# Gate and up products of a two-layer block: integer weights kept as integers, activations split in two float32r parts on GpSimd

## The chip, the cores and the metric

The kernel runs on one core of a Trainium2 chip. The metric is the device time of one execution in microseconds (us), as the median of several runs. The engines are named as in the profile: PE is the matrix engine, with its weight loads shown apart as PEld; DVE is VectorE, ACT is ScalarE, POOL is GpSimd and SP is the sync engine, which issues the DMAs here. Each engine runs its own instructions in the order in which they are written and waits on semaphores for the others.

## What is computed

The input is x of shape (8, 512, 128) in float32: 8 batches of 512 tokens with 128 features. It goes through an attention layer A, a feed-forward block, an attention layer B (causal, with rotary embedding) and the same feed-forward block again. Each is added to what went in, and each sees its input after a layer norm. The part that the change touches is the feed-forward block:

```python
def _L0_ffn_ref(x, w_gate, w_up, w_down):
    SCALE = 1.0 / 127.0
    wg = w_gate.astype(x.dtype) * SCALE      # (384, 128) int32, values -127 to 127
    wu = w_up.astype(x.dtype) * SCALE        # (384, 128) int32
    wd = w_down.astype(x.dtype) * SCALE      # (128, 384) int32
    gate = jnp.einsum('bsd,hd->bsh', x, wg)
    up = jnp.einsum('bsd,hd->bsh', x, wu)
    h = jax.nn.silu(gate) * up
    return jnp.einsum('bsh,dh->bsd', h, wd)

x = x + attn_a(layernorm(x)); x = x + ffn(layernorm(x))
x = x + attn_b(layernorm(x)); x = x + ffn(layernorm(x))
```

## The kernel before, in words

The work is cut into 16 jobs: jobs 0 to 7 are the batches in layer A, jobs 8 to 15 the same batches in layer B. One job is one pass of `body(turn)` on every engine, here called a turn. A turn does the attention of its own batch in 16 quads, `u` = 0 to 15. Quad `u` belongs to head group `g = u // 4` and key block `kb = u % 4`, and has four heads.

In each quad PE does, in this order: two products `scores_t` (L549; keys times queries, four heads as two pairs of which each fills half of the rows of the array), the products `scores` of a group two groups ahead (L530; only for the row maxima), `weigh_values` for the quad before (L568; float32, probabilities times values), then the slot `step(turn, u, 0)`, then two more `scores_t` and two more `scores`, and the slot `step(turn, u, 1)`. ACT turns each `scores_t` result into probabilities (`exp`, L690); there are only two banks `ps_t`, so the product for head j waits for the exponential of head j - 2. DVE takes the maxima of the `scores` banks (`maxima`, L837), one instruction for each pair of heads. In layer B the key or query ranges are cut by causality, to 512, 384, 256 and 128 columns by `kb`, and small mask products (L554, L536) are added.

The two slots of a quad hold everything else that PE does, by hand-written tables: `TAIL` places the rest of the job before (its output projection, the middle norm and the feed-forward block), `FRONT_A` and `FRONT_B` the projections of batches to come. In `TAIL` the slots are `out_proj` (5, 1), `norm_mid` (7, 1), `gate0` (8, 1), `up0` (9, 1), `gate1` (10, 1), `up1` (11, 1), `gate2` (12, 1), `up2` (13, 1), and the down projection in three pieces at (14, 1), (15, 0) and (15, 1). All steps share one PSUM bank, `ps_step`: each waits on `step_read` until the one before has been read out. The transposed norm of the tail goes from `ps_step` to `normed_t["mid"]` by an ACT copy (L638). A gate product is followed by `tanh` on ACT (L673) and by `gate` on DVE (L819), an up product by `up` on DVE (L824); the down products take the result as `hidden`.

`project_hidden` (L468) is one float32 matmul of a 128x128 weight slice against the 512 token columns; the profile shows it as two records (x2). There are six in each of the 16 tails. Tails of jobs 0 to 13 sit in turns 1 to 14. Turn 15 uses `TAIL_IN_LAST`, with `gate0`, `up0`, `gate1` and `up1` in the quads and `gate2`, `up2` and `down` behind them. The tail of job 15 comes last and has nothing beside it: there the six products go to six banks.

The turns differ in what they carry. Turns 2 to 5 of layer A carry both fronts and a tail; turns 6 to 9 carry `FRONT_B` and a tail; turns 10 to 14 carry a tail alone. POOL does the norms' arithmetic (L945, L952, L958), the rotary products of layer B (`rope_1`, `rope_2`, L985 to L994), the copies of values into `vaug` (L974), parts of the splits (L978, L999, L1006, L1009) and the scaling of the attention output (L1017). Its place in the turn is written by the quad number too: `norm_1("mid")` at quad 6, `norm_2("mid")` at quad 7 with `split_maxima` behind it, `rope_1` at quad 8, `copy_values` and `rope_2` at quad 9.

Between two turns there is a chain that no table shortens: the last weighing of a job, ACT's copy of it (`copy_o`), DMAs that gather sums and heads, reciprocals, a DMA through memory that spreads them, `scale_attn` on POOL, then `out_proj`, the middle norm and its transpose. In the source the last of it is at quad 7 of the next turn.

## Time and profile before

| what | value |
|---|---|
| median of 3 runs | 978.26 us (976.59 to 978.4) |
| the profiled execution | 976.05 us, of which the span is 974.3 us |
| PE busy | 855.1 us, 88% of the span, 7232 matmul records |
| DVE busy | 669.6 us, 69% |
| ACT busy | 601.6 us, 62% |
| POOL busy | 276.8 us, 28% |
| granted clock of PE, mean over the span | 0.94 |

The span is the time from the first to the last instruction on the engines; 1.75 us of the profiled execution lie around it. The page of the profile lists the share that each engine was busy. Matmuls overlap in the array, so a busy PE is not a PE at its peak. The clock column says which part of full speed PE was granted in a stretch. The timeline gives each run of instructions with its start and length, and in brackets how long the engine was idle before and what ended the wait.

### The profile page before, as it was taken

To read this page: it belongs to the slowest core of one execution; us is meant where nothing else is said; L and a number is where in the kernel's file an instruction comes from. 1 tells how busy PE (TensorE), PEld (TensorE's weight loads), DVE (VectorE), ACT (ScalarE), POOL (GpSimd) and SP (SyncE) were. 2 spreads that over 40 slices of the span, in tenths; PEclk is the share of its full clock that TensorE was granted. 3 is DMA by queue.
4 is the path that set the end of the run, shared out by engine and by line. 5 is a ranking of instruction groups with operands and counts; after the bars stand their busy time and mean duration, and the time that the engine had idled before them with its cause. 6 is when DMAs were issued, how large, how long until landed. Compare 5 with 4: busy or idle time off the path is not lost.

```text
span 974.3 us, 21872 instructions
## 1 busy us (share of the span) xinstructions
PE 855.1 (88%) x7232; PEld 349.9 (36%) x7232; DVE 669.6 (69%) x1024; ACT 601.6 (62%) x1290; POOL 276.8 (28%) x371
## 2 busy tenths in 40 slices
PE   2697899999999999899898979979899998989875
PEld 1221122323233332222244444434445354545333
DVE  4687788888887897878866656646666566656413
ACT  1167777777777777777786745635555555655540
POOL 3321231544436345252442525220201111020200
PEclk9579999999999999999999989969989898989897
DMA  5914141235444244424215141421202121112000
GB/s 137 216 37 105 42 99 40 70 70 114 96 93 112 48 97 98 89 51 95 59 29 113 41 109 31 113 53 25 77 24 62 37 62 39 46 39 51 20 20 22
DMA packets 66582, 67.72 MB, mean 70 GB/s; under 512 B 17376, under 2 KB 49120, under 8 KB 66528
## 3 DMA queue, kind: packets, MB, share of 16 engines
q1 hardware_dynamic: 66528, 67.02, 28.8%
q8 instruction: 32, 0.52, 0.2%
q14 instruction: 22, 0.18, 0.1%
HBM read 33.69 MB, written 27.79 MB: 63 GB/s over the span
## 4 chain that ended last, share of the span: by engine, by line
PE 65%; issue 15%; ACT 5%; SPq 5%; DVE 4%; POOL 2%; DMA 2%; POOLq 0%; ACTq 0%; DVEq 0%
PE ps_o L568 18%; PE ps_t L549 14%; PE ps_step L470 9%; PE ps_s L530 6%; PE ps_step L477 4%; PE ps_step L442 3%; ACT probs L690 3%; DVE shift_words L837 2%; PE ps_step L437 2%; PE ps_s L536 2%; PE ps_step L448 2%; PE ps_t L554 2%; SPq L336 1%; SPq L353 1%; SPq L374 1%
## 5 line engine op out<-in xcount | busy, mean ns | idle before, releaser
L837 DVE TENSOR_REDUCE shift_words<-ps_s 128x2 f32<-128x1024 f32 (+3 forms) x512 | 516.1, 1021 | 170.1 <-PE ps_s L536 111.8
L690 ACT ACTIVATE probs<-ps_t 128x512 f32<-128x512 f32 (+3 forms) x1024 | 485.1, 520 | 198.3 <-PE ps_t L554 111.7
L549 PE MATMUL ps_t<-qr,kr 51*128 51x512 bf16 (+3 forms) x1024 | 238.5, 358 | 50.0 <-ACT probs L690 39.3
L568 PE MATMUL ps_o<-probs,vaug 128*32 128x512 f32 (+3 forms) x2048 | 239.6, 541 | 0.5 <-ACT probs L690 0.5
L530 PE MATMUL ps_s<-kr,qr 48*128 48x512 bf16 (+3 forms) x1024 | 215.3, 355 | 12.9 <-DVE shift_words L837 10.6
L549 PEld LDWEIGHTS ps_t<-qr,kr 51*128 51x128 bf16 x1024 | 67.2, 93 | 310.8 <-ACT probs L690 253.2
L1006 POOL TENSOR_TENSOR shift_words<-shift_words 128x16 f32<-128x16 f32 x64 | 13.8, 215 | 298.2 <-DVE shift_words L837 298.2
L554 PE MATMUL ps_t<-halves_b 64*128 64x128 bf16 (+1 forms) x1024 | 86.3, 209 | 0.0
L536 PE MATMUL ps_s<-halves_b 64*128 64x128 bf16 (+1 forms) x1024 | 80.3, 207 | 0.0
L554 PEld LDWEIGHTS ps_t<-halves_b 64*128 64x128 bf16 x1024 | 65.9, 99 | 17.6 <-issue 5.8
L536 PEld LDWEIGHTS ps_s<-halves_b 64*128 64x128 bf16 x1024 | 61.8, 98 | 15.4 <-issue 4.0
L530 PEld LDWEIGHTS ps_s<-kr,qr 48*128 48x128 bf16 x1024 | 58.2, 95 | 22.5 <-DVE shift_words L837 17.1
L819 DVE SCALAR_TENSOR_TENSOR gate_act<-tanh_g,ps_step 128x512 f32<-128x512 f32 x45 | 30.9, 688 | 47.8 <-ACT tanh_g L673 47.8
L568 PEld LDWEIGHTS ps_o<-probs,vaug 128*32 128x32 f32 x2048 | 40.9, 109 | 60.2 <-issue 40.8
L470 PE MATMUL ps_step<-normed_t_mid,wg 128*128 128x512 f32 x90 | 55.9, 706 | 2.2 <-DVE v_all L805 2.1
L477 PE MATMUL ps_step<-wd,hidden 128*128 128x128 f32 x384 | 54.5, 287 | 2.2 <-DVE hidden L824 2.2
L477 PEld LDWEIGHTS ps_step<-wd,hidden 128*128 128x128 f32 x384 | 46.2, 191 | 18.7 <-issue 11.3
L470 PE MATMUL ps_step<-normed_t_mid,wu 128*128 128x512 f32 x90 | 51.1, 650 | 1.4 <-DVE gate_act L819 1.4
L669 ACT COPY shift_rows<-ps_step 48x128 bf16<-48x128 bf16 x64 | 16.5, 258 | 51.4 <-PE ps_step L457 51.1
L945 POOL TENSOR_TENSOR rstd_mid<-var_eps_mid,minus_half 128x4 f32<-128x4 f32 x16 | 16.1, 1008 | 109.5 <-DVE var_eps_mid L777 109.5
L824 DVE TENSOR_TENSOR hidden<-ps_step,gate_act 128x512 f32<-128x512 f32 x45 | 30.9, 688 | 15.1 <-PE ps_step L470 13.6
L681 ACT COPY o_raw<-ps_o 128x512 f32<-128x512 f32 x64 | 37.1, 580 | 0.5 <-PE ps_o L568 0.5
(107 smaller groups left out, 685.1 us busy)
## 6 DMA issues: line engine op xcount, KB each, us to landing
parts_a<-qk_parts_A SPq DMA_DIRECT2D x56, 128.0 KB, 2.5
parts_b<-qk_parts_B SPq DMA_DIRECT2D x56, 128.0 KB, 2.5
qr<-parts_a SPq DMA_DIRECT2D x64, 96.0 KB, 2.6
kr<-parts_a SPq DMA_DIRECT2D x64, 96.0 KB, 2.7
qr<-parts_b SPq DMA_DIRECT2D x64, 96.0 KB, 2.5
kr<-parts_b SPq DMA_DIRECT2D x64, 96.0 KB, 2.5
o_cols<-o_raw SPq DMA_DIRECT2D x256, 16.0 KB
recip_cols<-recip SPq DMA_DIRECT2D x16, 256.0 KB, 3.6
```

The lines of the kernel that those rows point to most:

```text
L470: nc.tensor.matmul(bank, w[:, 128 * hb:128 * hb + 128], normed_t["mid"][:, :], start=True, stop=True).then_inc(step_written, 1)
L477: mm = nc.tensor.matmul(ps_step[:, 128 * i:128 * i + 128], hidden[:, hb, 128 * i:128 * i + 128], wd[:, 128 * hb:128 * hb + 128], start=hb ...
L530: mm = nc.tensor.matmul(bank[:, r, 0:keys], qr[part, g, pair, 128 * qt:128 * qt + 128], kr[part, g, pair, 0:keys], start=True, stop=layer ...
L536: mm = nc.tensor.matmul(bank[:, r, keys - 128 + first:keys], halves_b[part, EYE, half, :], halves_b[part, MASK_S, half, first:128], start= ...
L549: mm = nc.tensor.matmul(bank[:, q0:T], kr[part, g, pair, 128 * kb:128 * kb + 128], qr[part, g, pair, q0:T], start=True, stop=layer == LA)
L554: mm = nc.tensor.matmul(bank[:, q0:q0 + last], halves_b[part, EYE, half, :], halves_b[part, MASK_T, half, 0:last], start=False, stop=half ...
L568: mm = nc.tensor.matmul(ps_o[OROW * n:OROW * n + OROW, q0:T], vaug[:, g, kb, n, :], probs[:, kb % 2, j, q0:T], start=kb == 0, stop=kb == T ...
L681: nc.scalar.copy(o_raw[:, g % 2, :], ps_o[:, :]).then_inc(o_copied, 1)
L690: nc.scalar.activation(probs[:, kb % 2, j, q0:T], ps_t[j % 2][:, q0:T], ACT.Exp, scale=1.0 if layer == LA else float(DH) ** -0.5).then_inc ...
L819: nc.vector.scalar_tensor_tensor(out=gate_act[:, :], in0=tanh_g[:, :], scalar=1.0, in1=bank, op0=ALU.add, op1=ALU.mult).then_inc(step_read, 1)
L824: nc.vector.tensor_tensor(hidden[:, hb, :], bank, gate_act[:, :], ALU.mult).then_inc(step_read, 1)
L837: nc.vector.tensor_reduce(shift_words[:, g % 2, first:first + stride + 1:stride], ps_s[pair][:, :, 0:keys], AX.X, ALU.max, negate=True).th ...
```

## The change

`wg` and `wu` become float32r tiles that hold the integers themselves. The factor 1/127 of both goes elsewhere: into the scale of `tanh` for the gate, and into `wd`, which now carries the cube. A new tile `mid_parts` holds two float32r parts of the transposed middle norm: the norm rounded to float32r, and what is left of it. The new function `split_mid` makes them on POOL: it waits until ACT has copied the norm, casts, waits for its own cast, and subtracts. It stands at quad 8 of every turn with a tail, ahead of `rope_1`, and once more at the very end. `project_hidden` waits for `mid_split` and does two matmuls into the same bank, one for each part, where one float32 matmul stood.

```diff
-        wg = sb("wg", [128, HB * 128])
-        wu = sb("wu", [128, HB * 128])
+        wg = sb("wg", [128, HB * 128], F32R)
+        wu = sb("wu", [128, HB * 128], F32R)
+        mid_parts = sb("mid_parts", [128, 2, T], F32R)
...
-            def project_hidden(w, hb, number, bank=ps_step[:, :]):
+            def project_hidden(w, hb, job, number, bank=ps_step[:, :]):
                 step_bank(number)
-                nc.tensor.matmul(bank, w[:, 128 * hb:128 * hb + 128], normed_t["mid"][:, :],
-                                 start=True, stop=True).then_inc(step_written, 1)
+                pe.wait_ge(mid_split, 2 * job)
+                for part in range(2):
+                    mm = nc.tensor.matmul(bank, w[:, 128 * hb:128 * hb + 128], mid_parts[:, part, :],
+                                          start=part == 0, stop=part == 1)
+                mm.then_inc(step_written, 1)
...
-                nc.scalar.activation(tanh_g[:, :], bank, ACT.Tanh, scale=0.5).then_inc(tanh_done, 1)
+                nc.scalar.activation(tanh_g[:, :], bank, ACT.Tanh, scale=0.5 * WSCALE).then_inc(tanh_done, 1)
...
-            for dst, src, scale in ((wg, w_int[0], WSCALE), (wu, w_int[1], WSCALE), (wd, w_int[2], 0.5 * WSCALE)):
+            for dst, src, scale in ((wg, w_int[0], 1.0), (wu, w_int[1], 1.0), (wd, w_int[2], 0.5 * WSCALE ** 3)):
...
+            def split_mid(job, norm_mid):
+
+                before = 2 * (job - 1)
+                pool.wait_ge(step_read, norm_mid + 1)
+                pool.sem_inc(mid_seen, 1)
+                nc.gpsimd.tensor_copy(mid_parts[:, 0, :], normed_t["mid"][:, :]).then_inc(mid_split, 1)
+                pool.wait_ge(mid_split, before + 1)
+                nc.gpsimd.tensor_tensor(mid_parts[:, 1, :], normed_t["mid"][:, :], mid_parts[:, 0, :].bitcast(F32),
+                                        ALU.subtract).then_inc(mid_split, 1)
...
                         elif u == 7:
                             norm_2("mid", turn.job)
+                        elif u == 8:
+                            split_mid(turn.job, turn.number("norm_mid"))
...
             inverse_deviation("mid", JOBS)
+            split_mid(JOBS, LastTail().number("norm_mid"))
```

POOL at quads 7 and 8 of a looped turn of layer A, before. `normed_mid` is the middle norm, `shift_words` the maxima that `split_maxima` splits, `by_cos` and `by_sin` the rotary products:

```order
L958 TENSOR_TENSOR normed_mid<-centred_mid,rstd_mid 128x512
L1005 ISA
L1006 TENSOR_TENSOR shift_words<-shift_words 128x2x8
L1008 ISA
L1009 TENSOR_TENSOR shift_words<-shift_words 128x2x8
L983 REGISTER_ALU
L985 TENSOR_TENSOR by_cos<-qk_raw,cosines 128x1024
L987 TENSOR_TENSOR by_sin<-qk_raw,sines 128x1024
```

The same place of the changed kernel (its lines are numbered 17 higher from there on):

```order
L965 TENSOR_TENSOR normed_mid<-centred_mid,rstd_mid 128x512
L1022 ISA
L1023 TENSOR_TENSOR shift_words<-shift_words 128x2x8
L1025 ISA
L1026 TENSOR_TENSOR shift_words<-shift_words 128x2x8
L972 REGISTER_ALU
L974 CAST mid_parts<-normed_t_mid 128x512
L975 REGISTER_ALU
L976 TENSOR_TENSOR mid_parts<-normed_t_mid,mid_parts 128x512
L1000 REGISTER_ALU
L1002 TENSOR_TENSOR by_cos<-qk_raw,cosines 128x1024
L1004 TENSOR_TENSOR by_sin<-qk_raw,sines 128x1024
```

The cast and the subtraction now stand between the split of the maxima and the rotary products. Where a turn has no rotary products, the copy of values at quad 9 is what comes behind them.

PE at the end of quad 8 and the start of quad 9 of the same turn, before, with the semaphores that each instruction waits for. `ps_t` takes `scores_t`, `ps_s` takes `scores`, `ps_step` the step:

```order
L549 MATMUL ps_t<-qr,kr 128x512 [waits exp_done]
L530 MATMUL ps_s<-kr,qr 128x512 [waits max_done]
L530 MATMUL ps_s<-kr,qr 128x512
L431 REGISTER_ALU
L470 MATMUL ps_step<-normed_t_mid,wg 128x512 [waits step_read]
L544 ISA
L549 MATMUL ps_t<-qr,kr 128x512 [waits exp_done] x2
```

The same place of the changed kernel:

```order
L556 MATMUL ps_t<-qr,kr 128x512 [waits exp_done]
L537 MATMUL ps_s<-kr,qr 128x512 [waits max_done]
L537 MATMUL ps_s<-kr,qr 128x512
L435 REGISTER_ALU
L474 REGISTER_ALU [waits step_read]
L476 MATMUL ps_step<-mid_parts,wg 128x512 [waits mid_split]
L476 MATMUL ps_step<-mid_parts,wg 128x512
L551 ISA
L556 MATMUL ps_t<-qr,kr 128x512 [waits exp_done] x2
```

Nothing has moved on PE: one matmul has become two, and the first also waits for POOL.

## Rows read from the trace of the kernel before

**Rows 1.** The page, part 1: busy time, share and instructions of each engine.
```profile
PE 855.1 (88%) x7232; PEld 349.9 (36%) x7232; DVE 669.6 (69%) x1024; ACT 601.6 (62%) x1290; POOL 276.8 (28%) x371
```
**Rows 2.** Windows: busy time of each engine in a stretch, granted clock, DMA share, GB/s.
```profile
84.00:94.00 10.00, 7.72 (x49) 1.52 (x49) 7.41 (x7) 7.24 (x14) 0.00 (x0) 1.00 0.40 92
...
732.40:784.60 52.20, 47.49 (x568) 24.66 (x564) 32.77 (x52) 29.78 (x76) 7.10 (x16) 0.93 0.19 47
```
**Rows 3.** Groups by line and shape: busy us, mean ns of one, idle before and releaser.
```profile
L837 DVE TENSOR_REDUCE shift_words<-ps_s 128x2 f32<-128x1024 f32 x320 | 385.3, 1221 | 103.4 <-PE ps_s L530 51.1 <-PE ps_s L536 46.8 <-DVE x_all L810 4.1
...
L470 PE MATMUL ps_step<-normed_t_mid,wg 128*128 128x512 f32 x90 | 55.9, 706 | 2.2 <-DVE v_all L805 2.1
...
L819 DVE SCALAR_TENSOR_TENSOR gate_act<-tanh_g,ps_step 128x512 f32<-128x512 f32 x45 | 30.9, 688 | 47.8 <-ACT tanh_g L673 47.8
```
**Rows 4.** Timeline of PE in turn 3, layer A, quads 9 to 11: start, length.
```profile
259.00 1.13 PE L470 MATMUL ps_step<-normed_t_mid,wu 128*128 128x512 f32 x2
260.06 0.39 PE L549 MATMUL ps_t<-qr,kr 51*128 51x512 bf16 x2
...
263.36 0.39 PE L549 MATMUL ps_t<-qr,kr 51*128 51x512 bf16 x2
```
**Rows 5.** Timeline of PE in turn 0, layer A, two quads without a step product.
```profile
86.09 0.39 PE L549 MATMUL ps_t<-qr,kr 51*128 51x512 bf16 x2
...
89.18 0.23 PE L457 MATMUL ps_step<-identb,shift_words 128*128 128x128 bf16 x1
89.35 0.39 PE L549 MATMUL ps_t<-qr,kr 51*128 51x512 bf16 x2
```
**Rows 6.** The chain of waits in turn 3: start, us on the chain, what.
```profile
263.74 0.22 PE ps_s L530 x2
```
**Rows 7.** Timeline of PE, layer B: quads 2 to 4 (turn 12), 10 to 12 (turn 14).
```profile
741.40 0.28 PE L549 MATMUL ps_t<-qr,kr 51*128 51x256 bf16 x1 [0.32 <-ACT probs L690]
...
743.90 0.23 PE L549 MATMUL ps_t<-qr,kr 51*128 51x128 bf16 x1 [0.27 <-ACT probs L690]
...
745.82 0.56 PE L549 MATMUL ps_t<-qr,kr 51*128 51x512 bf16 x2 [0.21 <-ACT probs L690]
...
873.21 0.29 PE L549 MATMUL ps_t<-qr,kr 51*128 51x256 bf16 x2
...
876.22 0.24 PE L549 MATMUL ps_t<-qr,kr 51*128 51x128 bf16 x2
...
878.77 0.40 PE L549 MATMUL ps_t<-qr,kr 51*128 51x512 bf16 x2
```
**Rows 8.** Window behind the middle norm of turn 11, and the first gate product of turn 14.
```profile
708.00:712.00 4.00, 4.00 (x28) 1.46 (x22) 2.45 (x2) 2.30 (x5) 0.29 (x1) 0.50 0.01 1
...
866.66 2.08 PE L470 MATMUL ps_step<-normed_t_mid,wg 128*128 128x512 f32 x2
```
**Rows 9.** Groups by line and shape, POOL.
```profile
L1017 POOL TENSOR_TENSOR attn_t<-o_cols,recip_cols 128x512 f32<-128x512 f32 x15 | 19.1, 1272 | 26.1 <-DMA recip_cols<-recip 26.1
...
L999 POOL TENSOR_TENSOR qk_rest_B<-qk_rot,qk_parts_B 128x1024 f32<-128x1024 f32 x8 | 17.1, 2134 | 55.3 <-ACT qk_parts_B L664 55.3
...
L974 POOL COPY vaug<-v_all 128x128 f32 x36 | 10.5, 290 | 28.0 <-PE ps_o L568 28.0
...
L1070 POOL MEMSET vaug<- 128x2048 f32 x1 | 1.8, 1809 | 0.0
```
**Rows 10.** Timeline: the copy of the middle norm and the first gate product, turns 8, 11, end.
```profile
539.62 0.58 ACT L638 COPY normed_t_mid<-ps_step 128x512 f32<-128x512 f32 x1 [0.40 <-PE ps_step L437]
...
542.52 1.12 PE L470 MATMUL ps_step<-normed_t_mid,wg 128*128 128x512 f32 x2
...
706.94 0.58 ACT L638 COPY normed_t_mid<-ps_step 128x512 f32<-128x512 f32 x1 [3.32 <-PE ps_step L437]
...
710.06 2.07 PE L470 MATMUL ps_step<-normed_t_mid,wg 128*128 128x512 f32 x2
...
958.51 2.07 PE L470 MATMUL ps_s<-normed_t_mid,wg 128*128 128x512 f32 x2 [0.68 <-ACT normed_t_mid L638]
```

More of the change, by code:

```diff
@@ L28 @@
 I32 = mybir.dt.int32
+F32R = mybir.dt.float32r
 ACT = mybir.ActivationFunctionType
@@ L288, in hybrid_block_kernel @@
         tanh_done = sem("tanh_done")
+        mid_split = sem("mid_split")
+        mid_seen = sem("mid_seen")
         out_stored = sem("out_stored")
@@ L510, in step @@
                 elif name.startswith("gate"):
-                    project_hidden(wg, int(name[-1]), number)
+                    project_hidden(wg, int(name[-1]), turn.job, number)
                 elif name.startswith("up"):
-                    project_hidden(wu, int(name[-1]), number)
+                    project_hidden(wu, int(name[-1]), turn.job, number)
                 elif name.startswith("shift"):
@@ L627, in _ @@
                 elif name.startswith("gate"):
-                    project_hidden(wg, int(name[-1]), last.number("gate0"), gate_banks[int(name[-1])])
+                    project_hidden(wg, int(name[-1]), JOBS, last.number("gate0"), gate_banks[int(name[-1])])
                 else:
-                    project_hidden(wu, int(name[-1]), last.number("gate0"), up_banks[int(name[-1])])
+                    project_hidden(wu, int(name[-1]), JOBS, last.number("gate0"), up_banks[int(name[-1])])
         @block.scalar
```

## The prediction, made before the changed kernel ran

> **What bounds the kernel now.** I read the engine totals first [rows 1]. PE is busy 88% of the span, DVE 69%, ACT 62%, POOL 28%, so PE is the first candidate, but an average over 16 turns hides different limits. I then read the stretch of one layer B turn [rows 2]: PE 47.49 of 52.20 us, with a granted clock of 0.93. Then I compared, in each layer, a quad that holds a float32 product with one that holds none, because that shows what such a product costs where it stands, and not only how long it runs.
>
> In layer A a product quad takes 263.36 - 260.06 = 3.30 us [rows 4]. Two starts of the same half quad in turn 0, with no product between them, lie 89.35 - 86.09 = 3.26 us apart, of which 0.17 is a small transpose [rows 5]: 3.09 us bare. The product occupies PE for 260.06 - 259.00 = 1.06 us, but the quad is only about 0.2 us longer for it. The rest lies in time in which PE would have waited for exponentials, since each `scores_t` needs the bank that ACT is reading. DVE has its own floor there: two maxima of 1.221 and one gate or up instruction of 0.688 make 3.13 us a quad [rows 3]. So in layer A three limits lie within 0.2 us.
>
> In layer B there is more to win. Quad 10 takes 876.22 - 873.21 = 3.01 us with a gate product, quad 2, of the same width, 743.90 - 741.40 = 2.50 without. Quad 11 takes 878.77 - 876.22 = 2.55, quad 3 takes 745.82 - 743.90 = 1.92 [rows 7]. The bare quads also show PE waiting 0.2 to 0.3 us for ACT, which the product quads don't. From turn 10 on PE also stalls ahead of the middle norm; behind it the granted clock is 0.50, that is 1.2 GHz instead of 2.4, and a gate product takes 2.0 us instead of 1.06 [rows 8].
>
> **The product itself.** A float32 product is four passes over 512 columns. A pass at full clock is 0.22 us by the nearest row that shows 512 columns once, the bf16 pair on the chain of waits [rows 6]. Then 1.06 = 4 x 0.22 + 0.18, the last being weight load and start. If a float32r part is one pass of the same length, the product becomes 2 x 0.22 + 0.18 = 0.62 us and PE is given 0.44 us. No row shows a float32r matmul, so its price is bounded: from below by the bf16 pass, 0.22; from above by half the float32 product, 0.53, the length of one of its two records' worth of work. At the upper end nothing is saved. I take the lower end, since the float32 product agrees with four such passes. At half clock the same working gives 1.72 + 0.35 = 2.07 before and 0.86 + 0.35 = 1.21 after, a gain of 0.86.
>
> **What of the 0.44 us reaches the end.** (a) Layer A tails, turns 1 to 7: a product quad can fall from 3.30 us to no less than 3.09 (the bare quad) or 3.13 (DVE). I take 0.15 for each product, with 0.05 and 0.44 as bounds: 6 x 0.15 = 0.9 us a turn, 7 turns, **6.3 us**. (b) Turns 8 and 9, layer B at full clock: quad 11 could give the whole 0.44 (its margin is 0.63), quad 10 has a margin of 0.51, less the transpose of 0.17 that stands in it and not in quad 2, so 0.34; at quads 8, 12 and their likes ACT also has a `tanh` and the copy of the attention output, and I count little. Mean 0.30: 1.8 us a turn, **3.6 us**. (c) Turns 10 to 14: the first gate product at half clock gives 0.86, the five others 0.34 each, 1.7; together 2.56, less the wait of the next part, 0.15, makes 2.4 us a turn, **12.0 us**. (d) Turn 15 has four products ahead of its last weighing: 0.86 + 3 x 0.4, **2.0 us**. Its other two lie beside the DMA chain and give nothing.
>
> **The split on POOL.** It adds a cast and a subtraction of 512 columns. The subtraction with two full operands is the 1.27 us of the attention scaling [rows 9]. The cast is not shown. A copy of 128 columns takes 0.29 and a memset of 2048 takes 1.81, about 0.8 ns a column with some 0.19 of start [rows 9]; for 512 columns that is 0.60. The upper bound is a second two-operand instruction, 1.27. I take 0.60, so the split lasts 0.60 + 1.27 + 0.1 for the wait in between, about 2.0 us. The Trainium skill (GPSIMD Engine Reference, section 3.1) gives 769 ns for a tight loop over 512 elements on this engine, and says that elementwise work belongs on VectorE. An estimate from that page makes the cast some 0.17 us dearer, which in eight turns without slack would take 1.4 us off the gain; no row here shows such a copy.
>
> Is it on the path? In turn 8 ACT's copy ends at 540.20 and the gate product starts at 542.52: 2.3 us, slack 0.3 [rows 10]. In turn 11 the copy ends at 707.52 and the product starts at 710.06: 2.5 us, slack 0.5 [rows 10]; other turns without a front have somewhat less, hence the 0.15 above. In turns 2 to 5 the value projection and its read-out stand in between, and there is more room. So PE is covered, by 0.3 to 0.5 us. If that cover goes (the cast at 1.27), turns 8 to 15 lose about 0.3 us each, 2.4 us.
>
> What is queued behind the split on POOL: the rotary products in turns 2 to 9, which now begin about 2.0 us later (2.6 in turn 8, where POOL would otherwise not have waited for ACT). ACT's cast at quad 11 waits for them, and POOL in turn waits for that cast: 55.3 us in 8 turns, 6.9 each, 1.05 of them the cast itself [rows 9]. That leaves several us in the mean, so I cost it at nothing. The copy of values at quad 9 also comes later; it feeds a group three ahead. SP issues nothing for the split. PE has one register instruction and a wait more at a product; both pass while the array works.
>
> **The last tail.** Here nothing hides the split: the first gate product began right behind the ACT copy, at 958.51 [rows 10], and will begin about 2.0 us later. Against that, at half clock, the first product is 0.86 shorter, and the following ones no longer hold up `tanh` and DVE. I take the sum as **0**, with 2 us to either side.
>
> **The sum.** 6.3 + 3.6 + 12.0 + 2.0 + 0 = 23.9 us. The profiled execution took 976.05, which gives 952.2. The median of the three runs lies 2.2 above it and the lowest 0.5 above; I add 1.3 and forecast **953.5 us**.
>
> **The rivals.**
> (1) *PE is the bound everywhere.* Then each full-clock product gives 0.44. Turns 1 to 7: 42 x 0.44 = 18.5; turns 8 and 9: 5.3; turns 10 to 14: 5 x 3.06 = 15.3; turn 15: 2.2. That is 41 us, **936**. For it: the chain of waits goes through PE alone in turn 3. Against it: the bare quads [rows 5, 7]. Chance 0.12.
> (2) *The loops of ACT and DVE hold nearly all of it.* Only the first gate products at half clock pay (6 x 0.86 = 5.2) and about 0.06 for each of the 76 others (4.6), and with a clock that stays low longer this is all: 10 us, **967**. For it: rows 5 and the DVE floor. Against it: the margins in rows 7. Chance 0.26.
> (3) *A shorter product lets the clock fall.* PE would be busy for less of each turn. At 1.2 GHz the new product costs 1.21 us, more than the old one at full clock, and the other array work of its quad doubles too; at an estimated 1 us for each of six quads in seven turns that is 42 us against a gain of 24: **994**. Against it: in turn 0 PE was busy 7.72 of 10 us and kept a clock of 1.00 [rows 2]. Chance 0.02. The Trainium skill (TensorE: Matmul & The Clock Gate, HAM oscillation) says that gaps between bursts bring the clock down; by that rule layer A would lose the clock only if it got longer gaps than turn 0 has, and the row of turn 0 is as the rule has it.
> (4) *Slower: a float32r part is no cheaper than half a float32 product.* Place: PE at L476, at 0.53 us a part or more. Then a product stays at 1.06, nothing comes in, and what the split adds is left: about 2.0 us in the last tail and 0.15 to 0.3 in the eight turns before, together some 4 us on the median of 978.3: **982**. It decides from 0.53 us a part upwards. If both parts also showed their own weight load of 0.18, each product would be 0.36 longer and the time some 1000. Against it: the four equal passes. Chance 0.07.
> (5) *The same within 0.2%*: between (2) and (4), parts of about 0.45 us each. Chance 0.05.
>
> **How the numbers follow.** The forecast's own case, 945 to 962, has 0.48. With (1) at 0.12, (2) at 0.26, (3) at 0.02, (4) at 0.07 and (5) at 0.05 that is 1. Faster by over 0.2% (about what a measurement of this kernel can tell from no change) are the forecast, (1) and (2), 0.86; the same is (5), 0.05; slower are (3) and (4), 0.09. The range from 940 to 970 takes in the forecast, most of (2) and the upper edge of (1), and leaves out about 0.18.
>
> **What would show it.** In the profile after, L476 should show two records a product, each about 0.2 us of array time, and the next `scores_t` some 0.6 us behind the product's start; product quads should be 3.1 to 3.2 us in layer A, 2.6 (quad 10) and 2.1 (quad 11) in layer B. The cast should be near 0.6 and the subtraction near 1.27. The wait at the first gate product for `mid_split` should be under 0.3 us in turns 8 to 15 and 2 us at the end. The forecast is wrong if product quads of layer A fall below 3.05 us or don't fall at all, if parts take over 0.3 us, or if the granted clock falls in layer A.

## The result

The changed kernel took 967.57 us (median, 964.82 to 968.54), the kernel before 978.09 us (976.59 to 978.4) on the same chip. The ratio is 0.9894 [0.9874, 0.9913]: the change gains 10.5 us. The forecast was 953.5 us, a gain of 24.8, with a range of 940 to 970. The sign and the range held, the size did not: the time lies almost on that of the second rival, 967.

The profiled execution of the changed kernel took 968.52 us, of which the span is 966.7 us. First the engine totals and the granted clock in 40 slices:

```profile
PE 843.4 (87%) x7232; PEld 361.8 (37%) x7232; DVE 668.2 (69%) x1024; ACT 599.8 (62%) x1290; POOL 307.0 (32%) x403
...
PEclk9579999999999999999998998978989897979767
```

Against [rows 1], PE is busy only 11.7 us less, although 96 products that are each 0.44 us shorter would make some 42 us. The records of the products in the quads are indeed 36 us shorter together, but those of other matmuls grew: a record of several matmuls also counts the time in which the second waits for its bank, and more of the run was at the lower clock. POOL has the 32 instructions of the split, 30 us. The digits of the clock fall to 7 and 6 at the end; the mean is 0.92, where it was 0.94.

The groups of the new instructions (line, engine, operation, out<-in, count, then busy us and mean ns, then idle time ahead):

```profile
L476 PE MATMUL ps_step<-mid_parts,wg 128*128 128x512 f32 x90 | 36.2, 486 | 3.4 <-DVE v_all L812 2.4 <-POOL mid_parts L976 0.9
L974 POOL CAST mid_parts<-normed_t_mid 128x512 fp32r<-128x512 f32 x16 | 9.8, 611 | 13.8 <-ACT normed_t_mid L645 13.8
L976 POOL TENSOR_TENSOR mid_parts<-normed_t_mid,mid_parts 128x512 fp32r<-128x512 f32 x16 | 20.3, 1268 | 1.3
```

The mean record of a gate product fell from 706 [rows 3] to 486 ns. Cast and subtraction took 0.611 and 1.268 us; 0.60 and 1.27 had been forecast. The product itself shows in the timeline of PE, layer A, turn 3 (start, length, engine, line, operation):

```profile
259.74 0.73 PE L476 MATMUL ps_step<-mid_parts,wg 128*128 128x512 f32 x2
260.40 0.75 PE L556 MATMUL ps_t<-qr,kr 51*128 51x512 bf16 x2
...
261.30 1.06 PE L575 MATMUL ps_o<-probs,vaug 128*32 128x512 f32 x8
...
262.84 0.73 PE L476 MATMUL ps_step<-mid_parts,wu 128*128 128x512 f32 x2
```

The next `scores_t` starts 260.40 - 259.74 = 0.66 us behind the product, where 1.06 stood [rows 4] and 0.62 was forecast. The quad from this gate product (`gate1`) to the up product behind it takes 262.84 - 259.74 = 3.10 us. Between the same two products of the kernel before it was 265.62 - 262.30 = 3.32 us, 0.22 more:

```profile
262.30 1.13 PE L470 MATMUL ps_step<-normed_t_mid,wg 128*128 128x512 f32 x2
...
265.62 1.12 PE L470 MATMUL ps_step<-normed_t_mid,wu 128*128 128x512 f32 x2
```

But the `scores_t` pair in the second line shows 0.75 us where [rows 4] has 0.39: PE now waits in the middle of it for an exponential.

The last tail is the one place where the split has nothing beside it:

```profile
949.45 1.09 PE L441 MATMUL ps_step<-identf,normed_mid 128*128 128x128 f32 x4 [4.71 <-DVE normed_mid L790]
953.42 1.19 PE L476 MATMUL ps_s<-mid_parts,wg 128*128 128x512 f32 x2 [2.89 <-POOL mid_parts L976]
954.41 1.05 PE L476 MATMUL ps_s<-mid_parts,wu 128*128 128x512 f32 x2
...
960.29 0.38 PE L484 MATMUL ps_step<-wd,hidden 128*128 128x128 f32 x1 [1.41 <-DVE hidden L831]
```

From `norm_mid` to the first product it is 953.42 - 949.45 = 3.97 us, where it was 1.76 (the first product began at 958.51 [rows 10], `norm_mid` at 956.75 in the same trace). Against that, the products now follow 0.85 us apart at half clock behind the first, and the down projection comes 2.45 us sooner behind the first one (6.87 instead of 9.32). The two cancel, as the forecast said: 0 with 2 to either side, measured -0.23. They cancel only where the products run at half clock; with the clock held (e8b and e9 below) the last tail is 2.2 us longer with the change, 22.99 against 20.82.

### Where the time went, turn by turn

Both traces were cut at the start of each output projection, and within a turn at the first gate product and the first down piece. Differences in us, after less before, in the two profiled executions:

| stretch | forecast | from output projection to output projection | of this, first gate product to down |
|---|---|---|---|
| before turn 1 | 0 | -1.43 | |
| (a) turns 1 to 7 | -6.3 | +1.10 | -4.2 |
| (b) turns 8 and 9 | -3.6 | -3.00 | -2.9 |
| (c) turns 10 to 14 | -12.0 | -6.64 | -7.0 |
| (d) turn 15 | -2.0 | +2.66 | |
| last tail | 0 | -0.23 | |
| sum | -23.9 | -7.54 | |

In (a) two things stand against the gain of the products. In turn 5 PE waited for the shift rows:

```profile
409.58 0.46 PE L556 MATMUL ps_t<-qr,kr 51*128 51x512 bf16 x2 [2.52 <-DMA qr<-shift_rows]
```

In the trace of before this wait is 1.11 us. Turn 5 of the changed kernel took 59.87 us, 1.6 more than its turns 2 to 4, where before it took 57.89, 0.9 less. The traces of e1 and e3 below have a long wait too (1.95 and 2.25), those of e2, e4, e5 and e7 have 1.12 or less: it varies from run to run, and e1 has float32 products. And at the end of turn 7 the clock fell where it had not before. Two windows of the changed kernel (busy us of PE, PEld, DVE, ACT, POOL, then granted clock, DMA share, GB/s):

```profile
525.00:533.00 8.00, 7.67 (x55) 4.01 (x55) 3.79 (x5) 3.71 (x9) 2.49 (x3) 0.57 0.39 93
...
932.00:943.00 11.00, 7.76 (x28) 6.03 (x28) 2.85 (x5) 1.18 (x2) 0.00 (x0) 0.53 0.12 34
```

In the trace of before the granted clock of 525 to 533 is 1.00; e1, with float32 products, has a stretch of 6.8 us at half clock in the same place. The second window is turn 15. Added up from the granted clock in the trace, PE ran 118.5 us of the execution of before at 1.2 GHz and 152.8 us of the changed kernel's: ahead of turn 1 37.5 and 34.1, in turns 1 to 9 20.5 and 31.8, in turns 10 to 14 37.5 and 43.3, from turn 15 on 22.9 and 43.6. That made the clock the first suspect.

The profiled execution of the changed kernel is one of its slower ones (968.52 us), and that of before is faster than all of its timed ones (976.05); so the profiles differ by 7.5 us and the medians by 10.5.

### The profile page after: what moved, and what is told of

Read it like the earlier page. It is cut to its first block, busy times and chain, and to the rows that moved or that the text cites. A ratio compares the mean times of both kernels' runs of the same rounds, so it can differ in the third digit from the quotient of the medians.

```text
span 966.7 us, 22034 instructions
## 1 busy us (share of the span) xinstructions
PE 843.4 (87%) x7232; PEld 361.8 (37%) x7232; DVE 668.2 (69%) x1024; ACT 599.8 (62%) x1290; POOL 307.0 (32%) x403
## 4 chain that ended last, share of the span: by engine, by line
PE 65%; issue 14%; ACT 7%; DVE 5%; SPq 4%; POOL 3%; DMA 2%; POOLq 0%; ACTq 0%; DVEq 0%
PE ps_o L575 19%; PE ps_t L556 15%; PE ps_s L537 6%; PE ps_step L476 6%; PE ps_step L484 5%; ACT probs L697 3%; PE ps_step L446 3%; PE ps_step L441 2%; DVE shift_words L844 2%; PE ps_s L543 2%; PE ps_t L561 2%; ACT o_raw L688 2%; PE ps_step L452 2%; PE ps_step L468 1%; SPq L357 1%
## 5 line engine op out<-in xcount | busy, mean ns | idle before, releaser
L556 PE MATMUL ps_t<-qr,kr 51*128 51x512 bf16 (+3 forms) x1024 | 254.7, 361 | 52.0 <-ACT probs L697 39.5
L575 PE MATMUL ps_o<-probs,vaug 128*32 128x512 f32 (+3 forms) x2048 | 243.6, 549 | 0.5 <-ACT probs L697 0.5
L537 PE MATMUL ps_s<-kr,qr 48*128 48x512 bf16 (+3 forms) x1024 | 223.7, 359 | 12.4 <-DVE shift_words L844 9.7
L556 PEld LDWEIGHTS ps_t<-qr,kr 51*128 51x128 bf16 x1024 | 70.8, 93 | 290.2 <-ACT probs L697 225.2
L561 PE MATMUL ps_t<-halves_b 64*128 64x128 bf16 (+1 forms) x1024 | 90.7, 212 | 0.0
L543 PE MATMUL ps_s<-halves_b 64*128 64x128 bf16 (+1 forms) x1024 | 84.8, 210 | 0.0
L561 PEld LDWEIGHTS ps_t<-halves_b 64*128 64x128 bf16 x1024 | 69.1, 101 | 18.7 <-issue 7.2
L543 PEld LDWEIGHTS ps_s<-halves_b 64*128 64x128 bf16 x1024 | 65.0, 100 | 16.1 <-issue 5.2
L476 PE MATMUL ps_step<-mid_parts,wg 128*128 128x512 f32 x90 | 36.2, 486 | 3.4 <-DVE v_all L812 2.4
L817 DVE TENSOR_TENSOR x_all<-ps_step,x_all 128x512 f32 (+1 forms) x32 | 22.1, 691 | 23.9 <-PE ps_step L484 19.3
```

Of the source, the lines that this page charges most:

```text
L476: mm = nc.tensor.matmul(bank, w[:, 128 * hb:128 * hb + 128], mid_parts[:, part, :], start=part == 0, stop=part == 1)
L537: mm = nc.tensor.matmul(bank[:, r, 0:keys], qr[part, g, pair, 128 * qt:128 * qt + 128], kr[part, g, pair, 0:keys], start=True, stop=layer ...
L543: mm = nc.tensor.matmul(bank[:, r, keys - 128 + first:keys], halves_b[part, EYE, half, :], halves_b[part, MASK_S, half, first:128], start= ...
L556: mm = nc.tensor.matmul(bank[:, q0:T], kr[part, g, pair, 128 * kb:128 * kb + 128], qr[part, g, pair, q0:T], start=True, stop=layer == LA)
L561: mm = nc.tensor.matmul(bank[:, q0:q0 + last], halves_b[part, EYE, half, :], halves_b[part, MASK_T, half, 0:last], start=False, stop=half ...
L575: mm = nc.tensor.matmul(ps_o[OROW * n:OROW * n + OROW, q0:T], vaug[:, g, kb, n, :], probs[:, kb % 2, j, q0:T], start=kb == 0, stop=kb == T ...
```

## The experiments

Two theories stood at the start. **Theory 1**: PE is what counts, and the clock takes the gain back, because a PE with less to do runs longer at 1.2 GHz. **Theory 2**: PE's shorter products meet other limits (the exponentials of ACT, the maxima of DVE), and the gain was never there. Ratios are against the kernel before on the same chip, from all timed runs of both; they are not exactly the quotient of the two medians.

### e1_f32_and_split: the split without its use

```diff
                 pe.wait_ge(mid_split, 2 * job)
-                for part in range(2): ... mid_parts[:, part, :] ...
+                nc.tensor.matmul(bank, w[:, 128 * hb:128 * hb + 128].bitcast(F32), normed_t["mid"][:, :],
+                                 start=True, stop=True).then_inc(step_written, 1)
```

> The changed kernel with its gate and up products turned back into one float32 matmul each; the split on POOL, its place and the wait of the products for it stay. It prices the split and the wait alone. Theory 1 (the gain comes from the shorter products, the split is hidden in every turn but the last tail): the time of the kernel before plus the 2.2 us that the last tail waits, 979 to 981 us. Theory 2 (the split costs in every turn and ate part of the gain): more than 985 us.

Measured: 981.57 us, ratio 1.0031 [1.0003, 1.0059]. The median lies 0.6 above theory 1's range and well below the 985 of theory 2. The split and its wait cost 3 us (0.3 to 5.8). Most of it is seen in the last tail:

```profile
960.75 1.09 PE L441 MATMUL ps_step<-identf,normed_mid 128*128 128x128 f32 x4 [4.71 <-DVE normed_mid L788]
964.73 2.05 PE L475 MATMUL ps_s<-normed_t_mid,wg 128*128 128x512 f32 x2 [2.89 <-POOL mid_parts L974]
```

3.98 us instead of 1.76, so 2.2. Turn 1 adds 0.69 (`norm_mid` to gate product 2.83 before, 3.52 here and in the changed kernel), each turn 2 to 5 adds 0.08, and turn 15 adds 0.46 (3.52 before, 3.98 here and in the changed kernel). Turns 10 to 14 show no wait for the split. With the split paid, the cheaper products alone bring the ratio from 1.0031 to 0.9894, some 13 us.

### e2_first_part_only: one pass instead of two

```diff
-                for part in range(2):
-                    mm = nc.tensor.matmul(bank, w[...], mid_parts[:, part, :], start=part == 0, stop=part == 1)
+                nc.tensor.matmul(bank, w[...], mid_parts[:, 0, :], start=True, stop=True)
```

> The changed kernel with the second part left out of every gate and up product, so each is one pass of 512 columns; the part that the kernel leaves out is the remainder of the split activations. It prices PE time in the product slots. Theory 1 (layer A is held by ACT and DVE, layer B by PE): 0.22 us less for some 35 products of layer B, about 960 us. Theory 2 (nothing is held by PE any more after the change): no gain, 967 to 968 us. If PE were the bound everywhere: 96 x 0.22 less, 947 us.

Measured: 969.73 us, ratio 0.9918 [0.9888, 0.9948], near theory 2's 967 to 968 and not at 960. Taking another 96 passes away brought nothing. The same quad of turn 3, PE:

```profile
261.45 0.49 PE L475 MATMUL ps_step<-mid_parts,wg 128*128 128x512 f32 x1
261.99 0.87 PE L554 MATMUL ps_t<-qr,kr 51*128 51x512 bf16 x2
...
263.01 1.07 PE L573 MATMUL ps_o<-probs,vaug 128*32 128x512 f32 x8
```

The product is shorter and the `scores_t` pair behind it longer by as much: from the product to `weigh_values` it is 263.01 - 261.45 = 1.56 us, and 261.30 - 259.74 = 1.56 in the changed kernel. Turns 2 to 4 last 58.25 us in both, to 0.01. What PE waits for is on ACT, here in the changed kernel:

```profile
259.63 1.09 ACT L697 ACTIVATE probs<-ps_t 128x512 f32<-128x512 f32 x2
260.60 0.60 ACT L680 ACTIVATE tanh_g<-ps_step 128x512 f32<-128x512 f32 x1
261.07 1.11 ACT L697 ACTIVATE probs<-ps_t 128x512 f32<-128x512 f32 x2
262.72 1.09 ACT L697 ACTIVATE probs<-ps_t 128x512 f32<-128x512 f32 x2 [0.54 <-PE ps_t L556]
263.69 1.05 ACT L671 CAST qk_parts_B<-qk_rot 128x1024 bf16<-128x1024 f32 x1
264.63 1.78 ACT L697 ACTIVATE probs<-ps_t 128x512 f32<-128x512 f32 x3
266.31 0.58 ACT L688 COPY o_raw<-ps_o 128x512 f32<-128x512 f32 x1
```

The first two exponentials of the half quad end at 260.72, and the two banks `ps_t` come free only with them. The second matmul of that `scores_t` pair starts only at 260.77. A product ahead of the pair is free as long as it ends before that: this is a chain from `scores_t` to exponential and back. In layer A theory 2 holds. For layer B e2 leaves the question open, because its time at 1.2 GHz grew to 160 us.

### e5_parts_kept_busy and e6_before_kept_busy: the clock held up

Where PE stands idle ahead of a stretch at half clock, it now gets bf16 matmuls whose result nobody reads, into a bank that is free and is overwritten next. e5 is the changed kernel with these, e6 the kernel before.

```diff
+            def keep_busy(count, bank):
+                rows = halves_b[:, :, :, :].rearrange("p k f c -> p (k f c)")[:, 0:T]
+                for _ in range(count):
+                    nc.tensor.matmul(bank, identb[:, :], rows, start=True, stop=True)
+
             def transpose_norm(kind, count, number, bank=ps_step[:, :], fill=0):
                 step_bank(number)
+                keep_busy(fill, bank)      # 10 in turns 10 to 15, 20 in the last tail
...
+                keep_busy(...)             # 7 ahead of the last output projection; 4, 5, 8 ahead of
+                                           # quad 4 of turns 6, 8, 9; e5: 12 ahead of the last gate0
```

> The changed kernel with idle PE filled: bf16 matmuls into the free bank (each about 0.22 us, none of them read) ahead of the middle norm of turns 10 to 15 (10 each), ahead of quad 4 of turns 6, 8 and 9 (4, 5, 8), and in the last tail ahead of its output projection (7), its middle norm (20) and its first gate product (12). No work of the reference is changed. Theory 1 (a large part of the expected gain was lost to stretches at 1.2 GHz, which were 34 us longer in the trace after than before): the half-clock stretches behind the filled waits go away, the time falls by 10 to 25 us, to 943 to 958. Theory 2 (the clock doesn't matter, since the chain of DMAs and POOL between two turns sets the time): 967 +- 2.

> The kernel before the change with the same idle PE filled in the same places (without the fill for the split, which it doesn't have). Theory 1: it gains from the clock too, some 10 to 18 us, to 960 to 968, and the difference between it and the changed kernel with the same fill is the gain of the change at an even clock, some 13 to 17 us, more than the 10.5 that the change brought. Theory 2: 978 +- 2.

Measured: e5 950.27 us, ratio 0.9702 [0.9661, 0.9742], as theory 1 expected. e6 957.72 us, ratio 0.9778 [0.974, 0.9816]; here theory 1 missed, in the time (960 to 968) and in the difference to e5. The time at 1.2 GHz fell to 87 and 78 us. The clock is worth some 17 to 20 us to both kernels alike, and with these fillings the change gains 7.5 us, not 13 to 17. The clock was not held equally, though: the mean granted clock of the timed runs is 0.961 in e5 and 0.969 in e6. Hence the runs e8b and e9 below. In e5 the split also came out from behind its cover: from `norm_mid` to the first gate product of turn 12 it is 3.46 us, in e6 3.03.

### e3_parts_in_layer_a and e4_parts_in_layer_b: half of the change each

```diff
-                    project_hidden(wg, int(name[-1]), turn.job, number)
+                    project_hidden(wg, int(name[-1]), turn.job, number, split=turn.job0 < NB)   # e4: >= NB
```

The split runs in both; where `split` is false the product is the float32 one. The last tail has float32 products in e3 and parts in e4.

> The changed kernel with the two-part products only in turns 1 to 7 (layer A); in turns 8 to 15 and in the last tail each product is again one float32 matmul, behind the same split and wait. Theory 1 (in layer A ACT and DVE hold the turn, and the trace gave 0.5 us a turn, 3.8 in all, against 2 to 4 us that the split costs): 976 to 979 us, no gain against the kernel before. By the forecast's sum layer A gives 6.3 us: 973. Half-clock stretches, if their length goes with the PE work of the tails of layer B, as long as in the kernel before (118 us in its trace) and not as after (153).

> The complement: two-part products in turns 8 to 15 and in the last tail, one float32 matmul in turns 1 to 7. Theory 1: nearly all of the measured gain comes from here, 970 to 972 us. If the two layers gave in the ratio of the forecast (6.3 to 17.6) of the 10.5 us measured: 970. If layer A gave most of it: 975 or more. Half-clock stretches about as long as in the changed kernel (150 us), if they lengthen with shorter products.

Measured: e3 976.71 us, ratio 1.0001 [0.9971, 1.0031]; e4 970.55 us, ratio 0.9945 [0.9918, 0.9973]. Both as expected. Against e1, which also has the split, the products of layer A give 3 us and those of layer B 8. In layer A the products hardly pay for the split; what the change gains comes from layer B. Their time at 1.2 GHz, 125 and 147 us, goes with the form of the products in layer B: 119, 125 and 125 us with float32 (before, e1, e3), 147, 146 and 153 with two parts (e4, e7, after), 160 with one (e2). These are one trace each, but the mean granted clock of all timed runs says the same: 0.93 to 0.95 in every run of the first three, 0.91 to 0.93 with two parts, 0.91 to 0.92 with one.

### e7_wait_part_by_part: wait for the cast alone

```diff
-                pe.wait_ge(mid_split, 2 * job)
                 for part in range(2):
+                    pe.wait_ge(mid_split, 2 * (job - 1) + part + 1)
```

> The changed kernel with the wait for the split taken part by part: the pass over the rounded part waits only for the cast, the pass over the remainder for the subtraction. Theory 1: the wait for POOL is on the path only in the last tail, where it saves 0.4 to 0.9 us, and in turns 10 to 15 where PE arrives early; 965 to 967.5 us. Theory 2 (the split is what ate the gain in the turns): 960 or less.

Measured: 965.46 us, ratio 0.9907 [0.9875, 0.9939]. In the last tail:

```profile
948.43 0.77 PE L476 MATMUL ps_s<-mid_parts,wg 128*128 128x512 f32 x1 [1.55 <-POOL mid_parts L974]
949.68 0.80 PE L476 MATMUL ps_s<-mid_parts,wg 128*128 128x512 f32 x1 [0.49 <-POOL mid_parts L976]
```

The first part's product now starts 2.64 us behind `norm_mid`, the second 3.89. Its ratio can't be told from that of the changed kernel; the trace shows the wait broken in two.

### e8_more_busy: both, and more filling

e5 with the waits of e7, filling ahead of quad 4 of turn 10 too (11 matmuls; the turn is taken out of the loop for this), in quads 8 to 15 of turn 15 (2 each, behind a wait for the last maxima), and behind the steps that follow it (6, 3, 3). Ahead of the last `gate0` there are 6 instead of 12.

> The changed kernel with idle PE filled as in the earlier run that kept it busy, the wait part by part, and fills where that run's trace still showed half clock: ahead of quad 4 of turn 10 (11 matmuls; that turn is taken out of the loop), two in each of quads 8 to 15 of turn 15, and behind the three steps that follow it. Theory 1 (the clock is worth some 0.5 us for each us at half clock that PE is the bound in): 3 to 8 us below the 950.3 of that run, 942 to 947. Theory 2 (turn 15 and the last tail are held by ACT, DVE and DMAs): 949 to 951.

Measured: 945.65 us, ratio 0.9712 [0.9674, 0.975], as theory 1 expected. This is the fastest version. Behind the loads at the start, PE has only about 7 us at 1.2 GHz.

### e8b, e9 and e10: the change at a held clock

Since e5 and e6 had left half-clock stretches in different places, three versions with the same filling were run on one chip: e8b is e8 once more, e9 is the kernel before (which needs no filling at the last `gate0`), e10 is e8 with only the first part's product.

```diff
-                for part in range(2):
+                for part in range(1):      # e10
```

> The version with the two parts and all the filling matmuls, once more, on the same chip as the float32 version with the same filling, so that the two can be compared. Both theories: 942 to 949 us.

> The kernel before with the same filling matmuls (quads 4, norm_mid, turn 15, last output projection, behind its steps). It shows what the change is worth where the clock hardly falls. Theory 1: with the clock held, the change gives what the turn lengths of the two profiles e6 and e5 say: G0 to D 18.55 to 16.72 us in turns 10 to 14 (9.2 us), 0.54 us in each of 7 turns of layer A (3.8), 1.46 in turns 8 and 9 (2.9), 1.5 in turn 15, less 0.8 in the last tail: 16 to 17 us above the version with two parts, 960 to 963 us. Then the clock did take half of the gain in the changed kernel. Theory 2: the medians of e6 and e5 are right and the difference is 6 to 9 us, 952 to 955 us; then the clock took nothing of the gain.

> The remainder's product is left out, everything filled. With the clock held, a product that is 0.22 us shorter still should gain in layer B: theory 1 (PE is the bound in layer B once the clock is held) 0.1 to 0.2 us for each of 40 products, 4 to 8 us, so 938 to 942 us. Theory 2 (ACT and the exponentials hold it already) no more than 2 us, 944 to 946 us.

Measured: e8b 947.06 us, ratio 0.9695 [0.9666, 0.9724]; e9 959.87 us, ratio 0.9816 [0.979, 0.9843]; e10 947.45 us, ratio 0.9689 [0.9657, 0.9722]. With the clock held the change gains 12.8 us, which lies between what theory 1 (16 to 17) and theory 2 (6 to 9) gave; the time of e9 itself lies 0.1 below theory 1's range. The timed runs of the two have the same mean granted clock, 0.973 and 0.972. Against the 10.5 us without filling, the clock took some 2 us on balance, a difference within the intervals, and a part of it belongs to the part-by-part wait. So most of the 14 us that were missing are not the clock's. And one pass fewer again brought nothing: e10 lies above theory 2's 944 to 946, not at 938 to 942.

The profiles agree with that only where the clock is equal: e9 still has 13.7 us at half clock in turns 10 to 14, e8b none. In turn 14 both are at full speed from end to end (length, busy us of PE, PEld, DVE, ACT, POOL, granted clock, DMA share, GB/s; e9, then e8b):

```profile
848.01:897.83 49.82, 47.31 (x579) 24.51 (x575) 32.94 (x51) 29.68 (x77) 6.87 (x15) 1.00 0.16 42
...
829.23:877.50 48.27, 45.77 (x579) 25.21 (x575) 32.75 (x51) 29.59 (x77) 8.71 (x17) 1.00 0.17 44
```

The change gives 1.55 us there, not the 2.4 of the forecast. Five such turns make 7.8 us; with 2.9 in turns 8 and 9, 3.2 in layer A, nothing in turn 15 (42.68 and 42.65 us) and 2.2 lost in the last tail, that is 11.7 of the 12.8 us.

Turn 12 at full clock, from the first gate product to the down projection. e9 (float32):

```profile
756.04 1.12 PE L478 MATMUL ps_step<-normed_t_mid,wg 128*128 128x512 f32 x2
759.32 1.12 PE L478 MATMUL ps_step<-normed_t_mid,wu 128*128 128x512 f32 x2
762.34 1.12 PE L478 MATMUL ps_step<-normed_t_mid,wg 128*128 128x512 f32 x2
764.88 1.12 PE L478 MATMUL ps_step<-normed_t_mid,wu 128*128 128x512 f32 x2
768.30 1.12 PE L478 MATMUL ps_step<-normed_t_mid,wg 128*128 128x512 f32 x2
771.58 1.12 PE L478 MATMUL ps_step<-normed_t_mid,wu 128*128 128x512 f32 x2
774.59 0.60 PE L485 MATMUL ps_step<-wd,hidden 128*128 128x128 f32 x3
```

e8b (two parts):

```profile
742.95 0.94 PE L485 MATMUL ps_step<-mid_parts,wg 128*128 128x512 f32 x2
746.10 0.73 PE L485 MATMUL ps_step<-mid_parts,wu 128*128 128x512 f32 x2
748.82 0.73 PE L485 MATMUL ps_step<-mid_parts,wg 128*128 128x512 f32 x2
750.97 0.74 PE L485 MATMUL ps_step<-mid_parts,wu 128*128 128x512 f32 x2
754.05 0.73 PE L485 MATMUL ps_step<-mid_parts,wg 128*128 128x512 f32 x2
757.21 0.73 PE L485 MATMUL ps_step<-mid_parts,wu 128*128 128x512 f32 x2
759.93 0.82 PE L493 MATMUL ps_step<-wd,hidden 128*128 128x128 f32 x5
```

e10 (one part), the same stretch, its first product, the third to the fifth, and the down projection:

```profile
744.12 0.50 PE L485 MATMUL ps_step<-mid_parts,wg 128*128 128x512 f32 x1
...
749.99 0.50 PE L485 MATMUL ps_step<-mid_parts,wg 128*128 128x512 f32 x1
751.96 0.50 PE L485 MATMUL ps_step<-mid_parts,wu 128*128 128x512 f32 x1
755.22 0.50 PE L485 MATMUL ps_step<-mid_parts,wg 128*128 128x512 f32 x1
...
761.10 0.94 PE L493 MATMUL ps_step<-wd,hidden 128*128 128x128 f32 x6
```

The stretch is 18.55 us in e9, 16.98 in e8b and 16.98 in e10. None of the three stretches has half clock in it. The distances from product to product fall by 0.13, 0.30, 0.39, 0.34, 0.12 and 0.29 us with the two parts, 0.26 in the mean. One pass fewer makes the third quad 0.18 shorter (1.97 against 2.15) and the next one 0.18 longer. The limit is met with two parts already, in layer B as in layer A: the float32 products stood in the way, two parts no longer do. The traces show this by the distances; what the limit is was read in layer A alone (the exponentials).

## Why the forecast was right in sign and wrong in size

**The prices were right.** Product 0.66 us (0.62), cast 0.61 (0.60), subtraction 1.27 (1.27), last tail -0.2 (0), split hidden in turns 8 to 14. In turn 1 (0.69 us), turns 2 to 5 (0.08 us each) and turn 15 (0.46) it was not; the forecast had nothing for these. The rivals of a dear part (4), of a clock that falls for the whole of layer A (3), and of a PE that bounds everything (1) fell. What failed is the step from PE's saving to the end of the kernel, term by term:

**(a) Layer A, 0.15 us a product.** The first gate product to the down projection gained 0.62 us in each of turns 2 to 5, the turn 0.54; turn 1 0.32, turns 6 and 7 some 0.35 each. That is 3.2 us, not 6.3. The two floors, the bare quad of 3.09 us and DVE's 3.13, were about right for the stretch from `gate1` to `up1`, which fell from 3.32 to 3.10; that from `gate0` to `up0` even fell below both, from 3.33 to 3.01. But that from `up0` to `gate1` gained 0.04, and that from `up1` to `gate2` became longer, 3.28 to 3.48. There ACT has a cast of 1.05 and a copy of 0.58 besides the exponentials and works without a pause (the rows under e2, from 262.72 on), where in the kernel before it waited 0.33 us for PE in the same stretch. So the 0.22 us that PE gained one stretch earlier were lost again. The forecast took one margin for six different quads. e2 shows that no more was to be had: with one pass instead of two the turn stayed at 58.25 us.

**(b) Turns 8 and 9.** 1.46 us a turn from gate to down, 1.8 forecast: nearly right.

**(c) Turns 10 to 14, the largest term.** Forecast 2.4 us a turn, measured 1.41 from gate to down and 1.33 for the turn. Two steps of it failed. The first gate product, at half clock, was to give 0.86 us. It did become that much shorter itself: in turn 14 the `scores_t` behind it starts 1.16 us after it, where the forecast had 1.21:

```profile
858.53 1.22 PE L476 MATMUL ps_step<-mid_parts,wg 128*128 128x512 f32 x2
859.69 0.51 PE L556 MATMUL ps_t<-qr,kr 51*128 51x384 bf16 x2
```

But from `gate0` to `up0` the five turns took 4.63 us in the mean before and 4.67 after. The forecast left the time at half clock as it was, and that grew: of these five stretches 14.5 us were at 1.2 GHz before and 20.1 us after. Where it is equal, the shorter product does pay. Two windows, before (turn 14) and after (turn 11), in which 4.75 and 4.68 us are at 1.2 GHz (the clock is the number behind the five engines):

```profile
866.66:872.15 5.49, 5.49 (x37) 1.73 (x35) 2.78 (x3) 2.22 (x6) 0.00 (x0) 0.57 0.07 13
...
705.46:710.42 4.96, 4.96 (x36) 1.88 (x34) 2.78 (x3) 2.24 (x6) 0.04 (x1) 0.53 0.08 15
```

That is 0.5 us less, and 0.4 in the pair with little half clock (3.89 in turn 13 before, 3.36 in turn 12 after, with 1.3 and 1.1 us at 1.2 GHz). So at equal half-clock time the product gave about its full-clock price, 0.44, and not 0.86. In the kernel before, each further us at 1.2 GHz made the stretch 0.46 us longer (from 3.89 to 5.49 us for 1.26 to 4.75 us). An estimate from this: 5.6 us more at half clock cost 2.6 us in the five turns, 0.5 each, which is all that the product gave. At full clock this first product gives little. In e8b it is 0.13 us to the next one less than in e9; in e5 it is 0.39 less than in e6 (2.89 and 3.28), but the product starts 0.43 us later, as it waits for the split. The second failed step is the 0.34 us for each of the other five products of a turn. Four distances gave 0.29 to 0.39, but that behind `gate2` 0.12: 0.29 in the mean.

**(d) Turn 15.** Forecast a gain of 2.0; the profile of the changed kernel has a loss of 2.66 (42.62 to 45.28 us). In e7, which differs from it only in a wait, the same turn took 41.99 us. This turn and what follows it run at half clock for 23 to 26 us with float32 products in layer B (before, e1, e3) and for 31 to 51 us without (e4, e7, after, e2). In e8b and e9, both at full clock there, it takes 42.65 and 42.68 us: the forecast's 2.0 us are not there even then, and with a long half-clock stretch the turn gets longer. How much the clock takes here can't be settled to better than a few us, because it changes from run to run.

**What was not in the sum.** A wait for the shift rows (2.5 us, in some runs) and a half-clock stretch at the end of turn 7 (1.7 us). Neither is shown to come from the change; e1, with float32 products, has both. The forecast had named a clock that falls in layer A as a sign of being wrong. It fell there for 8.6 us (turns 5 and 7), and for 9.3 us in e1.

Rival (2) named the right time. Of its reason the layer A half holds (ACT's loop sets the pace); the layer B half doesn't, since full-clock products there give 0.26 us each, not 0.06. It reached 967 by giving the first gate products their 0.86, which they did not have. It also named a clock that stays low longer, and that is what the traces show (118.5 and 152.8 us). Its time was right by luck in part: it gave too much to the first products and too little to the others of layer B. On the page cited in the forecast (the Trainium skill, GPSIMD Engine Reference, section 3.1): its 769 ns for a tight loop over 512 elements on this engine is above the 611 ns measured here, and the subtraction with two operands is above it, 1268 ns. Its rule that elementwise work belongs on VectorE was not put to a run: a split on VectorE was not tried. In turns 8 to 14 no wait for the split on POOL shows, so nothing could be won there; in the last tail, where the split costs 2.2 us and VectorE is free, it might.

Still open: why the half-clock time grows when layer B's products shrink (119 to 125, 146 to 153, 160 us), which the runs show as a row of numbers but not as a mechanism; and what share of turn 15's loss is chance.

## What to carry to other kernels

Price a faster instruction not by its own saving but by the distance between two fixed points around it, and take that distance for every slot in which it stands; where the next instruction waits for a bank that another engine frees, the saving turns into a longer wait there. Ask also for the end point: one run with the operation shortened further (e2, e10) tells at once whether anything is left to win, for the price of a line. For work in a stretch at half clock, ask whether the stretch keeps its length: here the shortened product gave its full-clock price at equal half-clock time, and the half-clock time grew enough to take it back.

## What the runs showed that was not expected

Matmuls that nobody reads, placed where PE would idle, made both kernels faster: the kernel before from 978.27 to 959.87 us (ratio 0.9816), the changed one to 947.06 (0.9695). It is the largest gain in this study, 18 to 21 us, and more than the change itself. The forecast had taken the half-clock stretches as given. They take no time from the chain, for they run while PE waits for POOL's middle norm; in turn 12 of e8b:

```profile
737.57 2.33 PE L441 MATMUL ps_step<-halves_b,identb 128*128 128x512 bf16 x10
739.92 0.66 PE L448 MATMUL ps_step<-identf,normed_mid 128*128 128x128 f32 x4
```

The record of ten matmuls fills what was an idle time of 2.4 us in the kernel before and in the changed one. Behind it (a window, with PE, PEld, DVE, ACT and POOL busy us, then the granted clock) PE keeps full speed:

```profile
740.00:744.00 4.00, 3.88 (x41) 2.07 (x43) 2.17 (x2) 3.23 (x7) 2.37 (x5) 1.00 0.10 28
```

Without the filling the same place ran at 0.50 [rows 8].

A float32r product of two parts takes 0.73 us as a record and a single one 0.50, so that a further pass of 512 columns costs 0.23 us at full clock, and what is left of the single record, 0.27 us, is not columns.
